# Both score matmuls of an attention step issued ahead of the products by key, in a four-layer kernel

## What was changed

In each step the second score is issued right behind the first, ahead of the products by key. The order on VectorE, ScalarE, GpSimd and the queues, and every wait, stay as they are.

```diff
                     if within(ahead[0]) and not lead(ahead):
                         score(*ahead, j, 2 * u)
+                        score(*ahead, j, 2 * u + 1)
                     now = keys_step(b, h)
                     if now:
                         scores_by_key(now[0], now[1] // 8, j, u)
-                    if within(ahead[0]) and not lead(ahead):
-                        score(*ahead, j, 2 * u + 1)
                     if within(behind[0]) and u == 1 and j in (1, 3):
                         weigh_values(*behind, j - 1)
                         weigh_values(*behind, j)
```

## The program it belongs to

```python
# first attention (x: B, S, E = 8, 512, 128; H = 16 heads of D = 8)
scores = einsum('bqhd,bkhd->bhqk', q, k) * scale
scores = where(causal, scores, -inf)
attn = softmax(scores, axis=-1)
ctx = einsum('bhqk,bkhd->bqhd', attn, v)
attn_out = ctx @ out_proj_w.T + out_proj_b
...
# second attention
influence = einsum('bqe,bke->bqk', X @ We.T, X @ We.T)
scores = einsum('bhqd,bhkd->bhqk', Q, K) * SCALE + 0.1 * influence[:, None]
attn = softmax(scores, axis=-1)
out = einsum('bhqk,bhkd->bhqd', attn, V)
```

## Where the time went without the edit

| | us |
|---|---|
| time, median of 3 runs (lowest, highest) | 1824.76 (1817.14, 1826.03) |
| profiled execution, its time | 1819.46 |
| profiled execution, its span | 1817.7 |
| busy over the span: PE, DVE, ACT, POOL | 1491.0, 1261.8, 1026.5, 825.7 |
| scores of the first attention, first and last start | 377.5 to 716.6 |
| scores of the second attention, first and last start | 922.5 to 1354.6 |
| DVE maxima of the first attention (L1198, x496) | 220.4 busy, mean 0.479 |
| DVE maxima of the second attention (L1198, x496) | 319.9 busy, mean 0.680 |

### Profiler output for the unedited kernel

How to read it: one execution, slowest core, us unless ns; L and a number is a source line. 1 busy time by engine, 2 the same in 40 slices (tenths; PEclk the granted TensorE clock), 3 DMA queues, 4 the chain that set the end, 5 groups by cost and what they waited for, 6 DMA issues and landing times. The chain is left out here.

```text
span 1817.7 us, 26884 instructions
## 1 busy us (share of the span) xinstructions
PE 1491.0 (82%) x8757; PEld 881.8 (49%) x8757; DVE 1261.8 (69%) x3276; ACT 1026.5 (56%) x1749; POOL 825.7 (45%) x935
## 2 busy tenths in 40 slices
PE   3788888569998899587679999999995867999980
PEld 1444455334444444333245554555552745777770
DVE  1656667368888887368677777877872555888875
ACT  2444555326666666234546777767775634777762
POOL 1244534545666654425721121122002565688875
PEclk8889899769999999688869999999997878999995
DMA  7800000212222220000534444444420012344415
GB/s 210 269 14 1 1 1 1 61 56 76 72 76 70 71 75 25 17 1 1 114 86 128 124 106 108 120 120 122 98 50 24 21 60 84 116 125 138 128 54 139
DMA packets 104521, 143.77 MB, mean 79 GB/s; under 512 B 31906, under 2 KB 72867, under 8 KB 101808
## 3 DMA queue, kind: packets, MB, share of 16 engines
q1 hardware_dynamic: 99392, 133.59, 26.8%
q0 software_dynamic: 4992, 8.48, 1.4%
HBM read 103.93 MB, written 57.22 MB: 89 GB/s over the span
## 5 line engine op out<-in xcount | busy, mean ns | idle before, releaser
L1198 DVE TENSOR_REDUCE ctx_nm<-ctx_s 128x1 f32<-128x512 f32 x496 | 319.9, 680 | 87.1 <-PE ctx_s L1354 86.3
L1198 DVE TENSOR_REDUCE rope_nm<-rope_s 128x1 f32<-128x128 f32 x496 | 220.4, 479 | 63.1 <-PE rope_s L1357 61.4
L1598 ACT ACTIVATE rope_probs<-rope_st 128x1024 f32<-128x1024 f32 (+1 forms) x256 | 171.5, 702 | 122.8 <-PE rope_st L1701 121.4
L1598 ACT ACTIVATE ctx_probs<-ctx_st 128x1024 f32<-128x1024 f32 x192 | 190.3, 1023 | 87.1 <-PE ctx_st L1701 83.5
L1354 PE MATMUL ctx_s<-att_kst,att_qst 96*128 96x512 f32 x496 | 210.8, 458 | 19.3 <-DVE ctx_nm L1198 8.4
L1354 PE MATMUL rope_s<-att_kst,att_qst 96*128 96x128 bf16 x496 | 145.3, 312 | 25.9 <-DVE rope_nm L1198 12.7
L1701 PE MATMUL ctx_st<-att_qst,att_kst 98*128 98x512 f32 x512 | 164.4, 404 | 2.4 <-ACT ctx_probs L1598 1.5
L1354 PEld LDWEIGHTS ctx_s<-att_kst,att_qst 96*128 96x128 f32 x496 | 95.8, 193 | 126.9 <-DVE ctx_nm L1198 51.9
L1463 POOL TENSOR_SCALAR_AFFINE_SELECT rope_probs<-rope_probs 128x256 f32<-128x256 f32 x256 | 97.9, 410 | 114.9 <-ACT rope_probs L1598 113.8
L2970 DVE TENSOR_TENSOR sw_hf<-sw_silu,sw_u 128x512 f32<-128x512 f32 x124 | 84.6, 682 | 84.2 <-ACT sw_silu L2728 52.4
L2728 ACT ACTIVATE sw_silu<-sw_g 128x512 f32<-128x512 f32 x124 | 74.3, 599 | 117.7 <-PE sw_g L110 92.3
(11 more groups left out here) (435 smaller groups left out, 3507.0 us busy)
## 6 DMA issues: line engine op xcount, KB each, us to landing
sw_raw<-in_L_ffn_all SPq DMA_DIRECT2D x24, 768.0 KB
sw_xs<-in_pad SPq DMA_DIRECT2D x65, 260.0 KB, 10.6
ctx_halves<-att_qk SPq DMA_DIRECT2D x24, 512.0 KB, 5.7
att_qst<-ctx_contexts SPq DMA_DIRECT2D x32, 384.0 KB
att_kst<-ctx_contexts SPq DMA_DIRECT2D x32, 384.0 KB
rope_halves<-att_qk SPq DMA_DIRECT2D x32, 256.0 KB, 3.3
att_qst<-rope_halves SPq DMA_DIRECT2D x32, 192.0 KB, 3.0
att_kst<-rope_halves SPq DMA_DIRECT2D x32, 192.0 KB, 3.3
```

The costliest lines, as they stand in the source:

```text
L1198: nc.vector.tensor_reduce(nm[:, g, j * T + t:j * T + t + 1], bank("s", b, n)[:, 0:keys], AXX, ALU.max, negate=True).then_inc(s_used, 1)
L1598: nc.scalar.activation(prob(n // GH % 2, n % GH)[:, u * units[0]:u * units[0] + units[u]], st_bank[u][:, 0:units[u]], ACT.Exp, scale=SCALE ...
```

## Forecast, written ahead of the run

TensorE and VectorE were taken as nearly balanced, tied by the ring of three score banks. Second attention 10 to 16 us slower, first between 5 us gained and nothing: about 10 us slower, 1835 us, range 1815 to 1852.

## Timing with the edit

New time over old: 1.0123, so slower.

The changed kernel takes 1843.24 us (1840.80 to 1845.85, 6 runs) against 1819.50 us (1817.14 to 1826.03, 6 runs) for the kernel before: a ratio of 1.0123, 95% interval 1.0105 to 1.0141, or about 22 us more (23.7 us between the medians). Some 10 us were forecast, on top of 1824.76 us, the median of the first three runs of the kernel before.

The account below looks back on a forecast made before the run.

Parts of the forecast that it names:

- VectorE is the slower side inside a burst of the second attention: Second attention: VectorE reduces eight scores in 4.98 us without a gap; TensorE reaches the value products just before it ends.
- the last step is what costs: End of a burst: the last score waits for a bank first, then the last products by key delay the value products.
- the 10 to 16 us that were forecast: Second attention: loss over some 34 held bursts of about 0.47 us each, a third of them perhaps absorbed.
- A burst that VectorE holds back gets about 0.47 us longer: Second attention: the last products by key, 0.47 us, come behind the last score's wait instead of filling it.
- some 34 of them: Held bursts in the stage's 432 us, from 71 waits on the maxima in 300 us, about three per held burst.
- a third is absorbed: Second attention: a third of the held bursts may have their added time absorbed by side work.
- Between 5 us gained and nothing: First attention: last products are one narrow matmul, and the earlier second score feeds VectorE sooner; 5 us gained to nothing.
- its strongest way to the other side: First attention: VectorE's waits for scores shrink by a third, about 17 us gained, second loses only some 4; 1812 us.
- the sum: Both attentions and the exponentials together: about 10 us slower.
- the exponentials would not matter: Exponentials move by under half a microsecond and have a bank of slack.

## Afterwards

### Why the prediction was right in direction and range, and too small in size

The forecast was about 10 us more, 1835 us in a range of 1815 to 1852, with even odds for more than 0.5% slower; it came to 1843.24 us, 1.2% slower.

**The main cause.** The change made the kernel about 22 us slower, 16.3 us of it in the second attention. TensorE's matmuls run in the order of the program in these traces, and a score waits until VectorE has reduced the score three places back in the ring of three banks. With the second score ahead of the products by key, that wait stands in front of ready products that used to fill it. In a burst (the eight scores and four units of products by key between two blocks of value products) they then push the value products back, while VectorE runs dry: its idle time before the maxima of the second attention rose from 87.1 to 107.1 us. Two results show it. The new order in only the last step ahead of each block of value products, in the second attention, cost about 21 us (ratio 1.0116); in the other three steps of four it cost about 6 us (1.0034). And with every maximum shortened to 128 keys the whole change cost about 6 us in place of 22, of which the second attention's stage lost 3.9 us in place of 16.3. The 4.9 us of the first attention have a cause of their own besides, casts of VectorE that are held beside GpSimd, told below.

**That VectorE is the slower side inside a burst of the second attention, and the last step is what costs: right.** In the kernel after, as before, VectorE reduces eight scores without a gap (4.87 us, before 4.98 us) and TensorE's last score now comes when a bank comes free. The stage lost 16.3 us, just over the top of the 10 to 16 us that were forecast.

**"A burst that VectorE holds back gets about 0.47 us longer", and some 34 of them: both sizes were off, in opposite ways.** In the burst of the second attention that was traced in detail (steps 28 to 31 of a batch) it was 0.25 us: 4.33 us from the first score to the first value product before (1099.28 to 1103.61), 4.58 us after (1106.97 to 1111.55). In the old order the last score of that burst hardly waited (its weights 0.06 us, its matmul not at all); the wait was that of the score before it, which started 3.19 us into the burst, 1.14 us ahead of the value products. Now the last score waits; it starts 3.67 us into the burst (one maximum later), 0.91 us ahead of them. So the wait moves by 0.48 us and the work behind it shrinks by the 0.23 us of the score itself. But nearly all bursts pay, not some 34 of them or 23 once a third is absorbed: over 56 bursts of the stage the time ahead of the value products went from 286.64 to 302.64 us, 0.29 us each, from 0.08 to 0.46 us by their place in the batch. That a third would be absorbed by side work was a guess without a row, and it was wrong; the bursts at the first four steps of each eight, in which VectorE also does the guard's work, paid most (0.34 to 0.46 us). With one size about twice too large and the other less than half of what it was, that their product came near the measured 16.3 us is in part luck.

**"Between 5 us gained and nothing" in the first attention: wrong, and the step that failed.** The new order there alone made the kernel about 12 us slower (ratio 1.0070), and the stage of the traces 4.7 to 4.9 us longer. The prediction had asked only whether VectorE is fed sooner. It hardly is: VectorE's waits for scores from 460 to 700 us are 35.6 us instead of 36.3, and the third off them that was its strongest way to the other side did not come. Three of a batch's eight bursts changed by 0.1 us or less ahead of the value products (3.16 us instead of 3.26 in the one at steps 4 to 7), and those at steps 12 to 15, 16 to 19 and 24 to 27 got longer in most batches, by 0.32, 0.03 and 0.12 us, as in the second attention. The bursts at steps 8 to 11 went both ways: two from 4.12 and 4.13 us to 4.53, and two from 5.59 and 5.60 us, where a subtraction for the guard took 1.3 us beside a GpSimd operation, to 4.54 and 4.53.

What the prediction missed besides is one burst of each batch, at steps 0 to 3, in which VectorE's casts for the guard (the maxima rounded and split for the products by key) run beside GpSimd's finishing operations. The same burst of the same batch, kernel before:

```profile
479.53 1.27 POOL L1443 TENSOR_TENSOR Y<-rope_z,rope_shift 128x512 f32<-128x512 f32 x1
...
480.30 0.53 DVE L1212 CAST rope_cut<-rope_rounded 128x16 f32<-128x16 bf16 x1
...
482.20 0.28 PE L1354 MATMUL rope_s<-att_kst,att_qst 96*128 96x256 bf16 x1 [0.67 <-DVE rope_nm L1198]
```

The timeline of the kernel after:

```profile
475.45 1.26 POOL L1443 TENSOR_TENSOR Y<-rope_z,rope_shift 128x512 f32<-128x512 f32 x1
...
475.65 1.09 DVE L1212 CAST rope_cut<-rope_rounded 128x16 f32<-128x16 bf16 x1
...
478.12 0.28 PE L1354 MATMUL rope_s<-att_kst,att_qst 96*128 96x256 bf16 x1 [1.72 <-DVE rope_nm L1198]
...
478.30 0.60 PE L1701 MATMUL rope_st<-att_qst,att_kst 98*128 98x512 bf16 x3
...
479.97 3.21 PE L1717 MATMUL rope_out<-rope_probs,att_vaug 128*32 128x512 f32 x16
```

The cast takes 1.09 us and ends when GpSimd's operation does (476.74 and 476.71), before the change 0.53 us. The second score of the third step then waits 1.72 us and starts 3.90 us into the burst (before 3.71), and three products by key that needed nothing from VectorE wait behind it; before the change those products (0.60 us) ran ahead of that wait, and the score waited 0.67 us. So part of the loss is the later maximum and part is again the wait in front of ready products; the burst's 5.32 us ahead of the value products became 5.74. With GpSimd's two finishing operations taken down to 8 of 128 columns the cast of this burst took 0.17 us, the longest wait of a score in it was 0.30 us, and nothing of the loss was left: 1810.90 us with the old order, 1810.96 us with the new one. (There the burst at steps 0 to 3 got 0.44 us shorter with the new order, which pays for the others that still got longer.) Shortening the maxima to 128 keys did not remove it (the stage still lost 8 us). Not settled is why the timed runs lost 12 us to this stage where the traces show 4.7 to 7.5. The Trainium skill, page "SBUF — State Buffer", section "Who interferes with whom", says that a cast of VectorE can need the port pair that it shares with GpSimd, and that whoever comes second then blocks for the whole of the other's instruction; the trace agrees, since the cast's end falls on that of GpSimd's operation within 0.03 us.

**The clock was left out of the sum.** Behind the 1.72 us wait TensorE fell to its lower level. Windows of the kernel after (PE busy first, granted clock after the five busy times):

```profile
476.00:478.00 2.00, 0.40 (x5) 0.21 (x3) 2.00 (x8) 1.07 (x2) 2.00 (x6) 1.00 0.00 0
478.00:480.00 2.00, 1.88 (x18) 1.23 (x20) 2.00 (x12) 1.06 (x2) 0.85 (x3) 0.93 0.05 4
480.00:482.00 2.00, 2.00 (x13) 0.56 (x16) 1.59 (x6) 0.72 (x2) 1.56 (x3) 0.50 0.02 2
```

TensorE had been busy 0.40 of 2 us; then it is granted 0.50 (1.2 GHz), and from the start of that block of value products to the next score it is 3.15 us instead of 1.64. It happened in two batches of the traced execution (3.15 and 3.02 us), 2.9 us together, of the 4.9 us that the stage lost; in the kernel before in none of the seven. The Trainium skill, page "TensorE: Matmul & The Clock Gate", section "What's actually happening", has the clock of the array at 1.2 GHz after idleness and 2.4 GHz when busy; the trace agrees with the two levels.

**That the exponentials would not matter: held.** The waits of the products by key for a bank that ScalarE still reads did not grow (in the second attention 1.4 us of matmul idle, before 1.5 us).

### What to carry to other kernels

Where instructions run in program order, put what is ready ahead of what may have to wait, above all at the last such wait before a long block that doesn't feed the engine waited for. Before a reordering is priced by average waits, go through the timeline of one whole period, with every engine in it: here one burst of each batch, in which VectorE's work is held beside GpSimd's, decided whether a whole stage lost time. And a longer wait of TensorE may cost more than its own length, in the clock of what follows.

### What the runs showed of the hardware that was not expected

- A cast of 128x16 elements on VectorE took 0.16 us by itself and up to 1.09 us beside a GpSimd operation of 128x512 elements; it ended with that operation. Its length depends on when it starts, so a mere reordering on TensorE changed it: the longest of this cast was 0.815 us before and 1.094 us after. All casts of the first attention's guard over 0.7 us, 12 before and 14 after, end 0.03 to 0.04 us behind a GpSimd operation.
- A subtraction of 128x16 elements on VectorE, with both inputs in SBUF, took 0.16 us in the middle and 1.33 us at most in the kernel before, and that one also ended 0.03 us behind a GpSimd operation (1.27 us); in the kernel after none took more than 0.44 us.
- In the kernel after, TensorE waited 1.72 us at the same place in the burst that begins at 474.2 us and in that of the next batch (521.2 us). Behind the first the clock fell to its lower level, behind the second it did not (value products 1.64 us). What decides which is hit is not settled by these runs.
- The schedule repeats closely: the burst at steps 0 to 3 of the second attention took 6.11 or 6.12 us up to its value products in each of five batches before the change, and 6.46 us in each after it, so differences of 0.1 to 0.5 us by place can be read from two traces.
